# Routing order and gather size in a decoder layer with 64 experts

## The edit

It does two things. In the routing, the count of the masks moves ahead of two shared-expert steps on TensorE, the codes and rows of the table are laid sooner on GpSimd and ScalarE, and the operations on the weights (`by_rank`, `w_pair`, `w_te`, `w_over`) move behind the row table on VectorE; of the shared expert's sixth tile the product moves from GpSimd to VectorE. And the gathers no longer follow the experts: the 64 x 96 slots are cut into 48 blocks of 128, nine small operations lay the row numbers out by blocks (32-row pieces moved between partitions), a ring of eight blocks receives the rows, and a ring of six transposed blocks (768 columns) is read by the experts 96 columns at a time. The scatters stay one per expert. Cut to its core:

```diff
+BLOCKS = E * CAP // P
+XRING = 8
+TRING = 6
+TCOLS = TRING * P
...
-        src_row = sb("src_row", [CAP, E], I32)
         dst_row = sb("dst_row", [CAP, E], I32)
         over_s = sb("over_s", [E, D])
-        xe = sb("xe", [CAP, RING, D])
+        xe = sb("xe", [P, XRING, D])
+        src_block = sb("src_block", [P, BLOCKS], I32)
         oe = sb("oe", [CAP, RING, D])
-        xeT = sb("xeT", [P, 2, KT, CAP])
+        xeT = sb("xeT", [P, KT, TCOLS])
...
+        def blocks_of(e):
+
+            return (CAP * (min(e, E - 1) + 1) + P - 1) // P
...
-            for j in range(4):
+            for j in range(3):
                 multiply_shared(j)
             pool.wait_ge(s["chosen_ready"], 1)
             lay_codes(0)
             lay_codes(1)
+            lay_codes(2)
+            multiply_shared(3)
+            lay_codes(3)
             multiply_shared(4)
-            lay_codes(2)
-            lay_codes(3)
-            multiply_shared(5)
...
-            def gather(e):
-                at_least(pool, s["xeT_made"], e - RING + 1)
-                pool.indirect_dma_start(xe[:, e % RING, :], None, h_rows,
-                                        bass.IndirectOffsetOnAxis(ap=src_row[:, e:e + 1], axis=0),
-                                        bounds_check=row_bound, oob_is_err=False).then_inc(gathered[e % RING], 16)
+            def gather(n):
+
+                at_least(pool, s["xeT_made"], n - XRING + 1)
+                pool.indirect_dma_start(xe[:, n % XRING, :], None, h_rows,
+                                        bass.IndirectOffsetOnAxis(ap=src_block[:, n:n + 1], axis=0),
+                                        bounds_check=row_bound, oob_is_err=False).then_inc(gathered[n % XRING], 16)
...
-            pool.wait_ge(s["src_ready"], 1)
-            for e in range(RING):
-                gather(e)
+            for n in range(XRING):
+                if n < 3:
+                    pool.wait_ge(s["src_ready"], n + 1)
+                gather(n)
             pool.wait_ge(s["dst_ready"], 1)
+            n = XRING
             for e in range(E):
                 scatter(e)
-                if e + RING < E:
-                    gather(e + RING)
+                while n < min(BLOCKS, XRING + (3 * (e + 1) + 3) // 4):
+                    gather(n)
+                    n += 1
...
+            shared_parts(3)
             act.wait_ge(s["chosen_ready"], 1)
             lay_rows(0)
             lay_rows(1)
             act.wait_ge(s["pos_made"], 1)
             nc.scalar.copy(more[:, :, :].rearrange("p j e -> p (j e)"), ps[:, 6, :]).then_inc(s["more_ready"], 1)
+            move_hidden(2)
+            lay_rows(2)
+            move_shared(1)
+            lay_rows(3)
...
-            ranks = [P, TILES, TOPK, TOPK]
-            link(nc.vector.tensor_tensor(by_rank[:, :, :, :], es[:, :, 0:TOPK].rearrange("p j (k a) -> p j k a", a=1).broadcast_to(ranks),
-                                         i8f[:, :, 0:TOPK].rearrange("p j (a n) -> p j a n", a=1).broadcast_to(ranks), ALU.is_equal))
-            link(nc.vector.tensor_tensor(by_rank[:, :, :, :], by_rank[:, :, :, :],
-                                         v8[:, :, 0:TOPK].rearrange("p j (a n) -> p j a n", a=1).broadcast_to(ranks), ALU.mult))
-            link(nc.vector.tensor_reduce(w_pair[:, :, :], by_rank[:, :, :, :], AX.X, ALU.add))
-            link(nc.vector.tensor_tensor(w_te[:, :, :], tmp[:, :, :], mask_b[:, :, :], ALU.mult))
...
-            nc.vector.tensor_scalar(src_row[:, :], src_f[:, :], 0.0, None, ALU.max).then_inc(s["src_ready"], 1)
+            by_four, three = src_f[:, :].rearrange("p (g r) -> p g r", r=4), src_block[:, :].rearrange("p (g c) -> p g c", c=3)
+            for c, r, first, rows, to in ((0, 0, 0, CAP, 0), (0, 1, 0, QUAD, 96), (1, 1, 32, QUAD, 0), (1, 1, 64, QUAD, 32),
+                                          (1, 2, 0, 2 * QUAD, 64), (2, 2, 64, QUAD, 0), (2, 3, 0, QUAD, 32), (2, 3, 32, QUAD, 64),
+                                          (2, 3, 64, QUAD, 96)):
+                ins = nc.vector.tensor_scalar(three[to:to + rows, :, c], by_four[first:first + rows, :, r], 0.0, None, ALU.max)
+                if (c, r, first) in ((0, 1, 0), (1, 2, 0), (2, 3, 64)):
+                    ins.then_inc(s["src_ready"], 1)
...
+            dve.wait_ge(s["sh_silu"], 6)
+            nc.vector.tensor_tensor(sh_h[:, 1, 0:MS], sh_s[:, 1, :], sh_u[:, 1, :], ALU.mult).then_inc(s["sh_mult_late"], 1)
+            link(nc.vector.tensor_tensor(w_te[:, :, :], tmp[:, :, :], mask_b[:, :, :], ALU.mult))
+            nc.vector.scalar_tensor_tensor(out=w_over[:, :, :], in0=before, scalar=float(CAP - 1),
+                                           in1=w_te[:, :, :], op0=ALU.is_ge, op1=ALU.mult).then_inc(s["over_ready"], 1)
...
+            def move_xeT(n):
+
+                dve.wait_ge(s["xeT_made"], n + 1)
+                at_least(dve, s["gu_made"], ((n - TRING + 1) * P - 1) // CAP + 1)
+                nc.vector.tensor_copy(xeT[:, :, n % TRING * P:(n % TRING + 1) * P],
+                                      ps[:, 2, 0:KT * P].rearrange("p (k n) -> p k n", k=KT)).then_inc(s["xeT_moved"], 1)
...
-            for j in (2, 3):
-                shared_gate_up(j)
-                shared_hidden(j - 1)
-                shared_down(j - 2)
+            shared_gate_up(2)
+            shared_hidden(1)
+            shared_down(0)
+            shared_gate_up(3)
             count_tokens()
+            shared_hidden(2)
+            shared_down(1)
             shared_gate_up(4)
             shared_hidden(3)
             shared_down(2)
-            shared_gate_up(5)
             table_part(0)
-            shared_hidden(4)
             table_part(1)
             table_part(2)
             table_part(3).then_inc(s["tab_made"], 1)
+            shared_gate_up(5)
...
+            def transpose_tokens(n):
+                pe.wait_ge(gathered[n % XRING], n // XRING * 16 + 16)
+                at_least(pe, s["xeT_moved"], n)
                 for k in range(KT):
-                    ins = pe.transpose(ps[:, 2, k * CAP:(k + 1) * CAP], xe[:, e % RING, k * P:(k + 1) * P], ident[0:CAP, 0:CAP])
+                    ins = pe.transpose(ps[:, 2, k * P:(k + 1) * P], xe[:, n % XRING, k * P:(k + 1) * P], ident[:, :])
...
-                pe.wait_ge(s["xeT_moved"], e + 1)
+                pe.wait_ge(s["xeT_moved"], blocks_of(e))
                 at_least(pe, s["he_ready"], e - 1)
                 for k in range(KT):
-                    ins = pe.matmul(ps[0:CAP, e % 2, 0:2 * M], xeT[:, e % 2, k, :], wgu_s[:, e % RING, k * 2 * M:(k + 1) * 2 * M],
+                    ins = pe.matmul(ps[0:CAP, e % 2, 0:2 * M], xeT[:, k, e * CAP % TCOLS:e * CAP % TCOLS + CAP], wgu_s[:, e % RING, k * 2 * M:(k + 1) * 2 * M],
...
-                if e + 3 < E:
-                    move_xeT(e + 3)
+                for n in range(blocks_of(e + 2), blocks_of(e + 3)):
+                    move_xeT(n)
...
-                if e + 3 < E:
-                    transpose_tokens(e + 3)
+                for n in range(blocks_of(e + 2), blocks_of(e + 3)):
+                    transpose_tokens(n)
```

More of the change, by code:

```diff
@@ L258, in decoder_layer @@
         wd_loaded = [sem(f"wd_loaded{i}") for i in range(RING)]
-        gathered = [sem(f"gathered{i}") for i in range(RING)]
+        gathered = [sem(f"gathered{i}") for i in range(XRING)]
         scattered = [sem(f"scattered{i}") for i in range(RING)]
@@ L661, in _ @@
             nc.scalar.copy(more[:, :, :].rearrange("p j e -> p (j e)"), ps[:, 6, :]).then_inc(s["more_ready"], 1)
+            move_hidden(2)
+            lay_rows(2)
+            move_shared(1)
+            lay_rows(3)
             shared_parts(4)
             move_hidden(3)
-            lay_rows(2)
-            lay_rows(3)
             move_shared(2)
@@ L969, in _ @@
                                         ALU.is_equal).then_inc(s["at_ready"], 1)
-            nc.vector.scalar_tensor_tensor(out=w_over[:, :, :], in0=before, scalar=float(CAP - 1),
-                                           in1=w_te[:, :, :], op0=ALU.is_ge, op1=ALU.mult).then_inc(s["over_ready"], 1)
             tab_row, tab_code = ps[0:CAP, TAB, 0:E], ps[0:CAP, TAB, E:2 * E]
@@ L986, in _ @@
                                            in1=dst_base[:, :], op0=ALU.mult, op1=ALU.add).then_inc(s["dst_ready"], 1)
[L987 to L991, removed]
+            dve.wait_ge(s["sh_silu"], 6)
[3 more added lines that the diff above has]
+                                           in1=w_te[:, :, :], op0=ALU.is_ge, op1=ALU.mult).then_inc(s["over_ready"], 1)
+            ranks = [P, TILES, TOPK, TOPK]
+            link(nc.vector.tensor_tensor(by_rank[:, :, :, :], es[:, :, 0:TOPK].rearrange("p j (k a) -> p j k a", a=1).broadcast_to(ranks),
+                                         i8f[:, :, 0:TOPK].rearrange("p j (a n) -> p j a n", a=1).broadcast_to(ranks), ALU.is_equal))
+            link(nc.vector.tensor_tensor(by_rank[:, :, :, :], by_rank[:, :, :, :],
```

(29 more changed lines are left out.)

## The program it belongs to

```python
scores = softmax(h @ gate_weight.T)              # (T, E)
# the 3 best of 8 groups of experts stay, then the 6 best experts
topk_w, topk_i = top_k(where(in_best_groups, scores, 0), 6)
flat = topk_i.reshape(-1)
oh = one_hot(flat, E)
pos = sum(cumsum(oh, axis=0) * oh, axis=-1) - 1  # place in the expert's queue
slot = flat * C + minimum(pos, C - 1)
buf = zeros((E * C, H)).at[slot].set(h[arange(T * K) // K]).reshape(E, C, H)
g = einsum('ech,emh->ecm', buf, Wg)              # M = 176
u = einsum('ech,emh->ecm', buf, Wu)
out = einsum('ecm,ehm->ech', silu(g) * u, Wd).reshape(E * C, H)
y = sum(out[slot].reshape(T, K, H) * topk_w[..., None], axis=1)
shared = (silu(h @ Sg.T) * (h @ Su.T)) @ Sd.T
x = x + y + shared
```

## Where the time went without the edit

| what | value |
|---|---|
| median of three runs | 566.59 us (564.33 to 567.78) |
| profiled execution, its time and its span | 568.32 us, 566.5 us |
| busy in the span: PE, DVE, ACT, POOL | 521.5, 231.4, 219.5, 223.0 us |
| 330 to 340 us: PE, DVE busy | 6.83, 6.79 of 10 us |
| 340 to 350 us: PE, DVE busy | 9.43, 9.69 of 10 us |
| 400 to 440 us: PE, POOL busy, DMA share, GB/s | 39.23, 30.53 of 40 us, 0.97, 287 |
| 520 to 540 us: PE, POOL busy, DMA share, GB/s | 19.79, 12.03 of 20 us, 0.41, 122 |

### Profiler output for the unedited kernel

One profiled execution on the slowest core, in us unless ns is written; L12 is line 12 of the kernel. 1 busy time (PEld: TensorE's weight loads), 2 busy tenths in 40 slices (PEclk: granted clock), 3 DMA queues, 4 the chain that ended last, 5 costly groups with the idle time before them and its releaser, 6 DMA issues. The chain is left out here.

```text
span 566.5 us, 9493 instructions
## 1 busy us (share of the span) xinstructions
PE 521.5 (92%) x3346; PEld 396.0 (70%) x3346; DVE 231.4 (41%) x602; ACT 219.5 (39%) x533; POOL 223.0 (39%) x223
## 2 busy tenths in 40 slices
PE   4999999999999999997899779799999999999996
PEld 3878887888878887886655456666666665666674
DVE  5223321333033321446677759922323322322127
ACT  2632243324432243334477544334433343334310
POOL 2721031103110031002476304557777777777500
PEclk9999999999999999998899879899999999999999
DMA  8389921100110000000000020028999999999276
GB/s 274 115 303 374 305 95 37 39 1 26 48 37 0 0 0 1 0 1 0 1 1 2 1 75 2 0 82 275 281 299 285 281 299 278 278 270 280 82 264 274
DMA packets 35062, 74.58 MB, mean 132 GB/s; under 512 B 5056, under 2 KB 10762, under 8 KB 34770
## 3 DMA queue, kind: packets, MB, share of 16 engines
q1 hardware_dynamic: 28882, 62.04, 34.0%
q0 software_dynamic: 6144, 12.08, 7.3%
HBM read 59.93 MB, written 14.68 MB: 132 GB/s over the span
## 5 line engine op out<-in xcount | busy, mean ns | idle before, releaser
L413 POOL TENSOR_TENSOR w_lo<-w_raw,w_hi 128x1024 fp32r<-128x1024 f32 x16 | 38.1, 2391 | 168.4 <-ACT w_hi L546 168.4
L1339 PE MATMUL ps<-wgu_s,xeT 128*96 128x352 f32 x256 | 86.3, 459 | 0.0
L506 POOL DMA_INDIRECT xe<-h_rows,src_row x64 | 63.3, 990 | 26.7 <-issue 15.9
L512 POOL DMA_INDIRECT y_rows<-oe,dst_row x64 | 61.0, 954 | 24.9 <-issue 13.1
L990 DVE COPY xeT<-ps 128x192 f32<-128x192 f32 x64 | 22.9, 358 | 116.3 <-PE ps L1331 116.3
L1355 PE MATMUL ps<-wd_s,heT 96*96 96x256 f32 x256 | 65.7, 380 | 0.0
L1339 PEld LDWEIGHTS ps<-wgu_s,xeT 128*96 128x96 f32 x256 | 41.5, 163 | 23.6
L1067 PE MATMUL ps<-w_hi,xT_hi 128*128 128x512 f32 x128 | 53.6, 419 | 0.0
L1067 PE MATMUL ps<-w_hi,xT_lo 128*128 128x512 f32 x128 | 50.2, 392 | 0.0
L1067 PE MATMUL ps<-w_lo,xT_hi 128*128 128x512 f32 x128 | 50.0, 391 | 0.0
L575 ACT ACTIVATE k_s<-ps 128x512 f32<-128x512 f32 x32 | 19.1, 598 | 70.8 <-PE ps L1067 70.8
(11 more groups left out here) (176 smaller groups left out, 999.6 us busy)
## 6 DMA issues: line engine op xcount, KB each, us to landing
wgu_s<-in_wgu SPq DMA_DIRECT2D x64, 352.0 KB, 6.6
wd_s<-in_wd SPq DMA_DIRECT2D x64, 176.0 KB
y_rows<-zeros SPq DMA_DIRECT2D x16, 384.0 KB, 12.0
y_t<-y_rows SPq DMA_DIRECT2D x8, 768.0 KB, 11.3
w_raw<-in_wq SPq DMA_DIRECT2D x4, 512.0 KB, 5.9
w_raw<-in_wk SPq DMA_DIRECT2D x4, 512.0 KB, 3.9
w_raw<-in_wv SPq DMA_DIRECT2D x4, 512.0 KB, 4.7
w_raw<-in_wo SPq DMA_DIRECT2D x4, 512.0 KB, 3.6
```

The lines of the kernel that those rows point to most:

```text
L413: pool.tensor_tensor(w_lo[:, part, :], w_raw[:, part, :], w_hi[:, part, :].bitcast(F32), ALU.subtract).then_inc(s["w_lo_ready"], 1)
L506: pool.indirect_dma_start(xe[:, e % RING, :], None, h_rows, bass.IndirectOffsetOnAxis(ap=src_row[:, e:e + 1], axis=0), bounds_check=row_bo ...
L512: pool.indirect_dma_start(y_rows, bass.IndirectOffsetOnAxis(ap=dst_row[:, e:e + 1], axis=0), oe[:, e % RING, :], None, bounds_check=y_boun ...
L1339: ins = pe.matmul(ps[0:CAP, e % 2, 0:2 * M], xeT[:, e % 2, k, :], wgu_s[:, e % RING, k * 2 * M:(k + 1) * 2 * M], start=(k == 0), stop=(k = ...
```

## Timing with the edit

The edit saved 1.3% of the run time.

The changed kernel took 560.69 us, the median of 9 runs (559.26 to 562.30), beside 567.88 us for the kernel before in the same rounds (564.33 to 574.04). The ratio is 0.9872 with a 95% interval of 0.9848 to 0.9896: about 7.2 us less. The profiled execution took 560.69 us, its span is 559.0 us against 566.5.

The account below looks back on a forecast made before the run. Bounds: a VectorE chain from token masks to row table, and GpSimd's gathers and scatters in the expert loop, for which TensorE waits. Sum: 566.6 - 2 (routing) - 6 (loop) = 558.5 us, range 553 to 564.

Parts of the forecast that it names:

- The mechanism: Expert loop: GpSimd pays 2.54 us per expert against TensorE's 2.38; 48 gathers instead of 64 cut this to 2.23 or 2.47.
- the lower case: Expert loop: GpSimd needs 2.23 us per expert if a gather of 128 costs as much as one of 96.
- busy DMA engines would keep part of the gain: Middle of the expert loop: DMA engines, busy 0.97, may keep some of the gain; no size given.
- 16.3 us of waits: Expert loop: TensorE's weight loads wait 16.3 us for gathers in the kernel before.
- more distance: Expert loop: gathers run nearly eight experts ahead instead of five, so TensorE should rarely wait for one.
- a step: Routing: weight operations leave the mask-to-key gap and the count starts behind the mask; table and first gather some 3 us sooner.
- the give-back: Routing: eight more small VectorE operations, and weights ahead of the first token move, leave 2 us at the first expert.
- The tail: After the last scatter: the time stays as it was.
- routing term: Before the expert loop: 2 us gained at the first expert.
- loop term: Expert loop: TensorE rarely waits for a gather, 63 x 0.1 us, about 6 us gained.
- The strongest way to slower: Expert loop: 128-slot gather over 1.4 us, blocks land later, about 570 us; chance 0.05 for slower by over 1%.

Follow-up runs that it names:

- another trace of the old order: Against the kernel before: 64 gathers of 96 slots kept, but a ring of eleven, so they run eleven experts ahead; 563.32 us, ratio 0.9936.

## Afterwards

### Why the prediction was right in the sum and wrong in the routing

**The main cause.** GpSimd, which issues the gathers and scatters, was slower per expert than TensorE. A gather of 96 slots took 0.99 us of GpSimd and a scatter 0.95, each with 0.3 us of issue behind it: 2.54 us per expert in the stretches where it never waited, against 2.38 us that TensorE needs. The kernel before shows it from scatter to scatter:

```profile
388.10 0.96 POOL L512 DMA_INDIRECT y_rows<-oe,dst_row  x1 [0.31 <-issue]
389.36 0.98 POOL L506 DMA_INDIRECT xe<-h_rows,src_row  x1 [0.30 <-issue]
390.64 0.96 POOL L512 DMA_INDIRECT y_rows<-oe,dst_row  x1 [0.30 <-issue]
```

It fell behind by 0.16 us per expert; after 20 experts the slack of the ring was used up and TensorE stood still for late gathers. The change removes this: the loop from the first to the last expert's SiLU fell from 155.95 to 147.88 us and the listed waits of TensorE for gathers from 21.0 us to nothing. The gathers of 128 slots with the old routing took 561.4 us, as good as both parts together (560.7); the new routing with the old gathers took 567.1 us, as slow as before (567.6). With GpSimd slowed by small fills to 2.49 us per expert, and 48 gathers kept, the time went back to 566.8 us.

**The loop.** The forecast gave it 6 us, 0.1 us per expert. It brought 8.1. The mechanism was right; the term was mis-sized. The 0.1 us came from an average of 2.48 us over all 63 steps, less 2.38. But the first two steps of the loop take only 1.35 us, 1.03 us less than the others each, and so the average was lower by what they save, about 2 us in all, and hid as much of the stalls. Without them the other 61 steps before average (155.95 - 2.70) / 61 = 2.51 us, 0.13 us above 2.38, which is 7.9 us.

The forecast left open whether GpSimd would need 2.23 or 2.47 us per expert and whether busy DMA engines would keep part of the gain. A gather of 128 slots took 1.03 us in the median against 0.98 for 96, so the lower case held: (4 x 1.22 + 3 x 1.33) / 4 = 2.22 us. The Trainium skill, on the page "DMA: Bandwidth & Descriptors", section "Anatomy of one DMA — SWDGE (gpsimd) path", calls the cost of generating descriptors small and says that many can be emitted before it shows. By that rule the trace agrees as far as slots stand for descriptors, with 6% more time for a third more slots. The DMA engines kept nothing: at a busy share of 0.96 to 0.97 they moved 301 to 307 GB/s where they had moved 287.

**The wait as a measure.** The forecast named 16.3 us of waits by weight loads for gathers, but took its term from the steps. With 4.7 us of waits by matmuls the list has 21.0 us; the steps show 7.9. TensorE's matmuls were idle for 4.8 of the 156.5 us from 376.54 to 533 us, so most of the listed waits of weight loads lay beside matmuls that were still running. The list overstated the loss almost threefold, and the steps were the better guide.

**The distance.** The forecast also counted on more distance: gathers issued nearly eight experts ahead of TensorE's transposes instead of five. That was not needed: a ring of six blocks, which holds the slots of eight experts like the ring before and so leaves the distance as it was, kept the whole gain (560.2 us). Distance can stand in for rate in part: 64 gathers in a ring of eleven experts took 563.3 us, half of the gain, and 2.7 of the 8.1 us in the loop, until late expert weights became the next wait (10.4 us). So with the small gathers a second limit stood behind GpSimd's rate. How much of the 8.1 us rests on its being gone was not measured.

**The routing.** Here a step failed. It said that table and first gather would come some 3 us sooner and the first expert product 2 us. Counted from VectorE's `chosen_e` operation, ahead of the masks in both kernels, the table was read 2.1 us sooner and the first product 0.1 us (another trace of the old order has the product 1.7 us sooner than the kernel before); the new routing with the old gathers was at most about 1.1 us faster by its interval. Three things were missed.

First, the codes that GpSimd now lays sooner run beside VectorE's mask operations and slow the two additions from 0.42 to 1.57 us each, so the masks are ready 2.3 us later. The Trainium skill, on the page "SBUF — State Buffer", section "SBUF: two separate sides", says that a VectorE operation with two inputs in SBUF and a GpSimd operation that reads SBUF block each other. The trace agrees: the mask additions have two such inputs, while the key operation, which takes one input from PSUM, took 0.69 us beside GpSimd's codes as well as without them.

Second, TensorE, whose next step is to count the masks, waits for them. It stood idle for 2.72 us, its granted clock was 0.50 of full speed from 354 to 356 us, the lower of its two levels (1.2 GHz), and the count took 3.1 us instead of 1.9. These two eat all that the moved weight operations and the sooner count would have given up to the key, which comes at 355.75 us instead of 355.56. With GpSimd's codes held until the masks were ready, TensorE was idle for 0.41 us and kept its full clock; the masks came 2.3 us sooner than in the change, the key 3.5 us and the first product 1.7 us. The rest of the key's 3.5 us went where those codes then ran, beside the later slot operations (1.72 us instead of 0.69 and 1.11 instead of 0.21). The key was then 3.3 us ahead of the kernel before and the table 3.8 us (3.1 against the other trace of the old order): the forecast's 3 us were there to be had. The table's 2.1 us in the change itself come behind the key. One key operation takes 0.69 us instead of 1.18 and the one-hot slots take 5.91 us instead of 7.08, with GpSimd busy beside the slots for 1.7 us instead of 3.3. And the table's last products run at a granted clock of 1.00 instead of 0.50, after which the table is read 0.96 us behind the last slots instead of 1.63; before, TensorE had stood idle for 2.45 us ahead of them.

Third, from the table to the first product it was 8.2 us before and is 10.2 after (7.3 to 8.2 in three traces of the old order, 10.0 to 10.2 in five of the new): the sixth shared tile's gate and up product, 2.6 us of TensorE, now lies behind the table. The forecast looked for the give-back in the eight small operations of VectorE and in the weights, and counted 1 us.

**The tail.** It was to stay; from the last scatter to the end it took 0.6 us longer, within the spread of the runs (27.8 to 29.2 us for this stretch). The sum (566.6 - 2 - 6 is 558.6, put down as 558.5) came near 560.69 by luck in its parts: a routing term that was 1.9 us too large met a loop term that was 2 us too small. What is left is mostly the tail and the 1.3 us by which the kernel before read higher in the paired rounds (567.88 against 566.59). The strongest way to slower, a gather of over 1.4 us, didn't come: the median was 1.03 us.

### What to carry to other kernels

When one engine issues all indirect transfers, add its instruction times and issue gaps per unit of work and set them against the engine that computes: here 0.16 us too much per expert stayed hidden for 20 experts and then cost 8 us. Fewer and larger indirect transfers cut the issuing engine's work almost in proportion to their number: three quarters as many gathers took 1.00 us per expert instead of 1.29. A deeper ring hides the lag without removing it, and here brought 2.7 of 8.1 us. Before a loop's loss is taken from an average step, leave out the steps that are short by design. Work moved off a chain must be followed to where it lands: here it slowed that chain from the next engine, or lay behind its end on the path to the same product. A late step also costs the engine that waits for it, when that engine's clock falls meanwhile: here 1.2 us.

### What the runs showed of the hardware that was not expected

- A DMA share of 0.96 or 0.97 was no ceiling: it read so at 282 GB/s with 64 gathers of 96 slots, at 301 to 307 GB/s with 48 of 128, and at 289 with these 48 and a slowed GpSimd. With the small gathers and an unstalled TensorE the weights took 12.1 us to land instead of 6.4. The cause is open; no run separated the number of the gathers from their shape.
- In the profile an indirect transfer works out at 48 packets at 96 slots and at 128: GpSimd's queue counts 6144 packets for 128 transfers before and 5376 for 112 after, for the same 12.08 MB.
- TensorE's granted clock fell to 0.50 behind an idle stretch of 2.72 us in the changed routing, and in the old one behind 2.45 us, where it read 0.50 from 364 to 368.3 us. Behind 0.41 us of idle time it stayed at 1.00.
- GpSimd's 0.3 us of issue behind an indirect transfer hid nothing of a small fill put there: the fill took 0.28 us and the step from scatter to scatter grew by 0.26 (1.48 us against 0.92 + 0.30).
- The scatters, unchanged in size, took 924 ns in the mean instead of 954 beside the larger gathers.
